# The place of two ScalarE copies in a linear attention of a fused network

**Profile.** One profiled execution on the slowest core, in us unless ns is written; L12 is line 12 of the kernel. 1 busy time (PEld: TensorE's weight loads), 2 busy tenths in 40 slices (PEclk: granted clock), 3 DMA queues, 4 the chain that ended last, 5 costly groups with the idle time before them and its releaser, 6 DMA issues. The chain is left out here.

```text
span 2620.6 us, 42900 instructions
## 1 busy us (share of the span) xinstructions
PE 2305.3 (88%) x16316; PEld 1260.3 (48%) x16496; DVE 1859.2 (71%) x3032; ACT 1300.1 (50%) x2526; POOL 1093.6 (42%) x900
## 2 busy tenths in 40 slices
PE   2899999999999999778878896758988987899998
PEld 1555555555555555445535453324444444334444
DVE  6576767777676776557757986638888884887765
ACT  3344444444444444344524344646767764556665
POOL 2233333323233321213334442545565554466665
PEclk9999999999999999888979998879999998899999
DMA  4110101010101000110010000010000000210000
GB/s 169 41 41 2 41 2 42 1 41 2 41 2 41 1 33 1 36 48 25 9 63 5 9 1 31 1 39 25 17 20 22 17 13 2 85 61 17 17 17 17
DMA packets 25714, 72.01 MB, mean 27 GB/s; under 512 B 3170, under 2 KB 12002, under 8 KB 23324
## 3 DMA queue, kind: packets, MB, share of 16 engines
q1 hardware_dynamic: 25500, 69.14, 7.4%
HBM read 63.89 MB, written 4.19 MB: 26 GB/s over the span
## 5 line engine op out<-in xcount | busy, mean ns | idle before, releaser
L524 PE MATMUL a_ring<-a_w,a_ot 128*128 128x512 bf16 x1504 | 337.2, 381 | 2.0 <-issue 0.3
L450 PE MATMUL a_ring<-x_high,a_w 128*128 128x512 bf16 x961 | 296.9, 380 | 1.6
L3136 PE MATMUL f_ring<-f_xt,f_wgu 128*128 128x512 bf16 x877 | 229.6, 381 | 3.1 <-DVE f_part L3299 0.6
L3299 DVE SCALAR_TENSOR_TENSOR f_part<-f_ring,f_s_cols,f_part 128x512 f32<-128x512 f32 x224 | 167.9, 749 | 89.5 <-ACT f_part L3209 86.5
L524 PEld LDWEIGHTS a_ring<-a_w,a_ot 128*128 128x128 bf16 x1536 | 146.0, 98 | 175.0 <-issue 9.7
L392 POOL TENSOR_TENSOR a_q_r<-a_q_se,a_minus_half 128x16 f32<-128x16 f32 x32 | 92.8, 2900 | 328.6 <-DVE a_q_se L706 328.6
L3209 ACT ACTIVATE f_part<-f_ring,f_s_cols 128x512 f32<-128x512 f32 x224 | 153.2, 685 | 117.7 <-PE f_ring L3136 117.6
L3073 POOL TENSOR_TENSOR f_part<-f_part 128x512 f32<-128x512 f32 x112 | 159.4, 1424 | 117.8 <-DVE f_part L3299 117.8
L450 PE MATMUL a_ring<-x_low,a_w 128*128 128x512 bf16 x512 | 194.6, 380 | 1.8 <-issue 0.2
L434 PE MATMUL a_ring<-a_w,ctx_high 128*128 128x256 bf16 x1024 | 172.4, 275 | 25.0 <-DVE a_w L743 21.8
L581 ACT ACTIVATE a_sc<-a_sc 128x1024 f32<-128x1024 f32 x32 | 33.8, 1057 | 314.5 <-DVE a_sc L651 314.5
(11 more groups left out here) (378 smaller groups left out, 5490.5 us busy)
## 6 DMA issues: line engine op xcount, KB each, us to landing
staged<-in_w SPq DMA_DIRECT2D x8, 2560.0 KB, 23.1
staged<-in_f_w SPq DMA_DIRECT2D x14, 768.0 KB, 4.0
x_res<-in_x SPq DMA_DIRECT2D x4, 1024.0 KB, 10.1
ctx_f<-in_ctxT SPq DMA_DIRECT2D x4, 1024.0 KB, 14.7
e_c_f<-in_ctx SPq DMA_DIRECT2D x8, 512.0 KB, 3.4
last_rows_f<-in_ctx SPq DMA_DIRECT2D x16, 256.0 KB, 2.9
last_ct<-in_ctxT SPq DMA_DIRECT2D x16, 256.0 KB, 2.7
out_x<-x_res SPq DMA_DIRECT2D x16, 256.0 KB, 2.0
```

The source lines that it names most:

```text
L450: last = nc.tensor.matmul(out[:], wg[a][:, cols:cols + HD0], env.xt[b][:, c, (k % NS) * W:(k % NS + 1) * W], start=(c == 0 and i == 0), st ...
L524: last = nc.tensor.matmul(out[:], ot[a][:, h, t * P:(t + 1) * P], wg[b][:, WO0 + h * D:WO0 + (h + 1) * D], start=(h == 0 and i == 0), stop ...
L3136: last = nc.tensor.matmul(bank(key)[:], wgu[:, c, i, k * P:(k + 1) * P], xt[p][:, n % 2, k, :], start=(p == 0), stop=(p == 1))
L3299: nc.vector.scalar_tensor_tensor(acc, bank(key)[:], s_cols[:, s % C3, i, k:k + 1], acc, ALU.mult, ALU.add).then_inc(dve_out, 1)
```

**Starting point.**

| what | value |
|---|---|
| median time (3 runs) | 2623.2 us (2621.74 to 2623.68) |
| profiled execution: time, span | 2622.39 us, 2620.6 us |
| busy in 1872 to 1928 us (two steps): PE, DVE, ACT, POOL | 50.25, 46.48, 39.39, 32.56 us of 56 |
| granted TensorE clock in that stretch | 1.00 |
| ScalarE copy of a bank of turned keys (L2795), mean | 589 ns |
| ScalarE exponential of a quarter of the queries (L2783), mean | 1057 ns |
| context copy of ScalarE (L2810), one a step, first and last start | 1773.9 and 2190.7 us |
| idle of VectorE before the scaling of the mixers (L2901), a step | 1.23 us |

**Reference program.**

```python
def _L3_xattn_ref(q, k, v, Wq, Wk, Wv, Wo, bo, g):      # b = 8, 8 heads of 64, n = 512
    qh = jnp.einsum('bcn,oc->bon', q, Wq).reshape(b, HEADS, DIM_HEAD, -1)
    kh = jnp.einsum('bcn,oc->bon', k, Wk).reshape(b, HEADS, DIM_HEAD, -1)
    vh = jnp.einsum('bcn,oc->bon', v, Wv).reshape(b, HEADS, DIM_HEAD, -1)
    qh = jax.nn.softmax(qh, axis=-2) * SCALE
    kh = jax.nn.softmax(kh, axis=-1)
    context = jnp.einsum('bhdn,bhen->bhde', kh, vh)
    out = jnp.einsum('bhde,bhdn->bhen', context, qh)
    out = out.reshape(b, HIDDEN, -1)
    out = jnp.einsum('bcn,oc->bon', out, Wo) + bo[None, :, None]
    norm = jnp.maximum(jnp.sqrt(jnp.sum(out * out, axis=1, keepdims=True)), 1e-12)
    return out / norm * g * np.sqrt(DIM)

x = x + jnp.tanh(g_xattn[3]) * _L3_xattn_ref(_layernorm(x, axis=-1), ctx_4096, ctx_4096, ...)
```

**Change tried.** ScalarE's list of a step has two pairs in another order. The copies of the first quarter of turned keys of tile T-1 stand ahead of the exponentials of the fourth quarter of the queries of tile T-2, and the copies of the fourth quarter ahead of the exponentials of the second quarter of the queries of tile T-1. No instruction is added or removed, and no other engine's list is touched.

```diff
             for T in range(NT + 3):
                 A, Bq, C, E = T < NT, 1 <= T <= NT, 2 <= T < NT + 2, T >= 3
+                if Bq:
+                    keys_out(T - 1, 0)
                 if C:
                     queries(T - 2, 3)
                 if Bq:
-                    keys_out(T - 1, 0)
                     keys_out(T - 1, 1)
                 if E:
                     output(T - 3)
...
                 if A:
                     keys(T, 1)
                 if Bq:
+                    keys_out(T - 1, 3)
                     queries(T - 1, 1)
-                    keys_out(T - 1, 3)
                 if C:
                     queries_out(T - 2, 1)
```

**After the run.** New time over old: 0.9923, so faster.

The changed kernel takes 2602.91 us (median of 4 runs, 2601.88 to 2605.97) against 2623.44 us before: 20.5 us less, a ratio of 0.9923 with a 95% interval of 0.9906 to 0.994. The profiled execution took 2601.88 us, its span is 2600.1 us against 2620.6.

The account below looks back on a forecast made before the run. A ring of hand-overs, no engine's work, was taken to bound the last attention's step. 1.0 + 0.3 = 1.3 us over 15 steps, 19 us, less end steps, gave 18 us off 2623.2: 2605.5 us, range 2599 to 2615.

Parts of the forecast that it names:

- The first quarter: Last attention, copies of the first quarter of turned keys put ahead of the exponential: squares, mixers and their scaling 1.0 us earlier.
- The path through ScalarE's square: First quarter: earlier second copies bring forward the squares, which wait for ScalarE's square, and the mixers and scaling by 1.0 us.
- The fourth quarter: Stall before the turned queries goes, but VectorE frees the ring bank late: only 0.3 of 1.23 us reaches the keys' maxima.
- The stated danger: Later exponentials delay VectorE's sums, or ScalarE stalls at an unready copy: about 0.7 us a step, 2634 us; slower 0.02.

**Why the prediction was right.**

The prediction was 2605.5 us with a range of 2599 to 2615, on a gain of 18 us; measured were 2602.91 us and 20.5 us.

**The main cause.** In the last attention TensorE works through a fixed list with few gaps (5.75 of 56 us idle), so a stall that goes shortens the step unless a new one appears. Two stalls in each step were waits for a ScalarE copy that stood behind an exponential not yet ready. The change took both out, and per step, 28.08 us long before, that gave 1.51 us. Over 15 steps it is 22.7 us. From the first to the last scaling of the mixers (the small products of the context with the output weights, once a step) it took 393.7 us instead of 415.8, so 22.1 us were measured: 1.5 us in each of the twelve middle steps, and 0.8, 2.0 and 1.0 us in the first and the last two. The next phase began 20.9 us earlier.

**The first quarter was said to give 1.0 us a step; it gave 1.14.** The reasoning was that the copy pair of the first quarter of turned keys fits into ScalarE's idle time, that the exponential slips by only 0.3 us, and that all behind it comes earlier up to ScalarE's square of the output, for which TensorE's squares (the sums for the norm) wait. With this move alone, the kernel took 2609.27 us, and a step 26.94 us. From start to start TensorE's balance is: keys to second transposes 0.75 us instead of 2.04, a gain of 1.29; these transposes 0.05 us less; but first context part to squares 1.35 us (1912.96 to 1914.31) instead of 1.16, since the squares wait longer for ScalarE's square, a loss of 0.19. The sum is 1.15. The term was sized 0.14 us too small: I let ScalarE's instructions follow each other at their full shown lengths, 1.06 to 1.08 us, while in the changed kernel they start 0.95 to 0.97 us apart (1910.10, 1911.07, 1912.02, 1912.97). The Trainium skill (Perfetto Trace Analysis, Per-instruction lifecycle) says that a shown instruction lasts until its writes are acknowledged, while the next may begin to fetch its data before that; the overlap of about 0.1 us here agrees.

**The path through ScalarE's square was right.** The changed kernel with the square one place later, behind the first key exponentials, took 2636.96 us, 34 us more. TensorE's wait before the squares grew from 0.27 to 1.61 us, and these 1.34 us a step are more than the whole gain of the first quarter. In the thirteen steps that had this wait they are 17 us. Another 15 us went with a lower granted clock behind the wait (0.72 in the mean of 6 us in one step), at a mean of 1.4 us in each of eleven steps.

**The fourth quarter was said to give only 0.3 of its 1.23 us; it gave 0.36.** The forecast was that VectorE works there without a gap and frees no earlier the PSUM bank that the third turned queries need. With this move alone the kernel took 2615.13 us and a step 27.72 us, and a new wait for VectorE, which scales the output rows out of that bank, stands before the third turned queries. From start to start, the removed stall is worth 1.29 + 0.05 us and the new one costs 0.97 us (1.99 instead of 1.02 us), which leaves 0.37. With both moves and VectorE's sums of the second query exponentials put behind that scaling, so that the bank came free in time, the kernel took 2587.46 us and the step lost exactly these 0.97 us.

**The stated danger did not come.** Later exponentials were to hold up VectorE's sums. The first of the two moved exponentials ends at 1912.13, and VectorE turns to its sums only at 1912.44, after its keys' maxima; nor did the second hold up anything. ScalarE waited 1.23 us for the first copies' transposes, in time in which it had been idle before. Nor did the denser work lower TensorE's granted clock, 1.00 before and after.

**What was off** is thus size alone: 1.3 us a step where 1.51 were measured, which over 15 steps is 3 us; the 1 us taken off for the first and last steps should have been nearer 2.

The Trainium skill (Perfetto Trace Analysis, Optimization Strategy) advises finding the gaps of the engine in question and what semaphore ends them, and then making that dependency start sooner. The trace agrees as far as the gaps go, but they were worth 1.14 and 0.36 us, though both showed as 1.2 us: what the engine waits for next had to be read as well.

**What to carry to other kernels.**

In a fixed list, put a copy that frees a buffer for the busiest engine ahead of an instruction that still waits for a third engine, if the copy is ready and the other one has slack. Price it by following the engine past the stall to the next thing it will wait for: two stalls of equal length were worth 1.14 and 0.36 us here. Measure a stall from start to start of the groups on both sides of it, not by the idle time in the bracket: 0.75 us in the bracket was 0.97 us of step.

**What the runs showed of the hardware.**

A somewhat longer stall came with a lower TensorE clock. With ScalarE's square one place later TensorE waited 1.61 us before the squares in thirteen steps, and ran the squares, a context part and the small mixers behind that wait. In one step the granted clock fell from 1.00 to a mean of 0.72 in the 6 us from 1896 on, and eight transposes that the changed kernel has done in 1.66 us (1916.93 to 1918.59) took 2.10 us. In the next step it had fallen before the mixers: 0.87 from 1924 to 1926 us, 0.50, the lower level of 1.2 GHz, from 1926 to 1928, and the context part took 1.97 us instead of 1.08. Only the first of the steps kept its full speed, at 27.91 us; the other eleven took 28.86 to 30.44. The changed kernel, with 0.27 us of wait at the same place, and the kernel before, with two waits of 1.2 us elsewhere in the step, stayed at 1.00. Where exactly it tips was not measured. The Trainium skill (TensorE: Matmul & The Clock Gate, The HAM clock gate) says that in three kernels measured the gate's setting was only ever half or full clock. The trace agrees: the 0.50 is the half, and 0.87 and 0.72 are then means over time at either.

A TensorE group that is split by a wait costs more than the idle time shown ahead of its second half: in the changed kernel the row of the matmuls gives 0.75 us and that of the weight loads 0.98 us (both at 1904.42), and the step lost 0.97 us when the wait went. Shown matmul ends are modelled: the first four transposes are shown with 0.66 us, while eight in a row take 1.02 us from start to start. The row of the weight loads is no better guide in general. At the two stalls that the change removed it showed 1.72 us and the row of the matmuls 1.22 and 1.23 us, and from start to start they were worth 1.34 us.
